# Layer normalisation of a graph kernel: centring by a product, squares on ScalarE, one scaling operation per chunk

### What is the reference?

```python
def _layernorm(x, axis=-1, eps=1e-05):
    m = jnp.mean(x, axis=axis, keepdims=True)
    v = jnp.var(x, axis=axis, keepdims=True)
    return (x - m) / jnp.sqrt(v + eps)
...
e = relu(_bn(edge_attr @ ee_w1 + ee_b1, ...)) @ ee_w2 + ee_b2
h = h + segment_sum(e, dst)
z = h + segment_sum(h[src], dst)
z = relu(_bn(z @ mlp_w1 + mlp_b1, ...))
z = relu(_bn(z @ mlp_w2 + mlp_b2, ...))
x = _layernorm(x + z, axis=-1)
```

### What does the change do?

TensorE multiplies the turned chunk by the matrix I - 1/128, in place of the identity, so that its rows arrive centred; this is a plain f32 product instead of a transpose. ScalarE squares the 512 columns into SBUF, VectorE sums the squares by row, ScalarE takes the root of sum/128 + eps, and VectorE takes the reciprocal and scales all chunks, each in one operation with a broadcast factor. ScalarE scales none any more. The new matrix is one more weight that is loaded at the start. The lists of stages are shorter.

```diff
             def _(pe):
-                def to_rows(c, s, n):
+                def center_rows(c, s, n):
                     pe.wait_ge(residual, c + 1)
-                    wait(pe, normed[s % 2], by_parity(c - BANKS, s))
-                    turn(pe, s, summed[:, s % 2, :], n).then_inc(turned2, 1)
+                    wait(pe, normed, c - (BANKS - 1))
+                    for k in range(PER):
+                        mm = pe.matmul(ps[0:n // PER, s, k * D:(k + 1) * D], summed[:, s % 2, k:n:PER], center[:],
+                                       start=True, stop=True)
+                    mm.then_inc(centered, 1)
...
                 def measure(c, s, n):
-                    dve.wait_ge(turned2, c + 1)
-                    for k in range(PER):
-                        ins = dve.bn_stats(ln_parts[0:q, s, k, :], ps[0:q, s, k * D:(k + 1) * D])
-                    ins.then_inc(ln_stat, 1)
-
-                def aggregate(c, s, n):
-                    for k in range(PER):
-                        ins = dve.bn_aggr(ln_out[0:q, s, k, :], ln_parts[0:q, s, k, :])
-                    ins.then_inc(measured, 1)
-                def invert_and_shift(c, s, n):
+                    dve.wait_ge(squared, c + 1)
+                    dve.tensor_reduce(ln_squares[0:q, s, :], by_row(squares[0:q, s % 4, :]), AX_X, ALU.add
+                                      ).then_inc(measured, 1)
+
+                def invert(c, s, n):
                     dve.wait_ge(rooted, c + 1)
-                    dve.reciprocal(ln_rstd[0:q, s, 0, :], ln_root[0:q, s, :]).then_inc(ln_inverse, 1)
-                    dve.wait_ge(ln_inverse, c + 1)
-                    dve.scalar_tensor_tensor(ln_rstd[0:q, s, 1, :], ln_out[0:q, s, :, 0], -1.0, ln_rstd[0:q, s, 0, :],
-                                             ALU.mult, ALU.mult).then_inc(ln_ready, 1)
+                    dve.reciprocal(ln_rstd[0:q, s, :], ln_root[0:q, s, :]).then_inc(inverted, 1)
                 def normalize(c, s, n):
-                    if s % 2 == 0:
-                        return
...
-                    for k in range(PER):
-                        ins = dve.tensor_scalar(staged_out[0:q, s % 4, k * D:(k + 1) * D],
-                                                ps[0:q, s, k * D:(k + 1) * D], ln_rstd[0:q, s, 0, k:k + 1],
-                                                ln_rstd[0:q, s, 1, k:k + 1], ALU.mult, ALU.add)
-                    ins.then_inc(normed[1], 2)
-
-                lagging(dve, [measure, aggregate, between, between, invert_and_shift, normalize], BANKS)
+                    dve.tensor_tensor(by_row(staged_out[0:q, s % 4, :]), by_row(ps[0:q, s, :]),
+                                      ln_rstd[0:q, s, :].unsqueeze(2).broadcast_to([q, PER, D]), ALU.mult
+                                      ).then_inc(normed, 1)
+
+                lagging(dve, [measure, between, invert, normalize], BANKS)
...
+                def square(c, s, n):
+                    act.wait_ge(centered, c + 1)
+                    wait(act, measured, c - 3)
+                    act.activation(squares[0:q, s % 4, :], ps[0:q, s, :], ACT.Square).then_inc(squared, 1)
...
-                def normalize(c, s, n):
-                    if s % 2:
-                        return
...
-                lagging(act, [relu] + 3 * [between] + [root] + 2 * [between] + [normalize], BANKS)
+                lagging(act, [relu, between, between, square, between, root], BANKS)
...
+        "center": laid(eye - np.float32(1.0 / D)),
```

More of the change, by code:

```diff
@@ L190, in build @@
         key = summed[:, 1, 0:DENSE * MIXED]
-        ln = sb("ln", [P, 8 * PER * 11])
+        ln = sb("ln", [P, 8 * PER * 3])
+        center = sb("center_sb", [P, P])
         src_dense = summed[:, 0, 0:DENSE * MIXED].bitcast(I32)
[L193 to L196, removed]
+        ln_squares, ln_root, ln_rstd = (ln[:, m * 8 * PER:(m + 1) * 8 * PER].rearrange("p (s k) -> p s k", s=8) for m in range(3))
         bits_of = [spare[:, k * DENSE * MIXED:(k + 1) * DENSE * MIXED].bitcast(I32) for k in (2, 3)]
@@ L213, in build @@
         root_ready, spread = sem("root_ready"), sem("spread")
-        WEIGHTS = 14 + 7
+        WEIGHTS = 15 + 7
         with nc.Block() as block:
@@ L244, in _ @@
                              (ee_w1bd, "ee_w1bd"), (low_rows[:], "low_rows"), (ee_w1, "ee_w1"), (ee_w2[:], "ee_w2"),
-                             (mlp_w1[:], "mlp_w1"), (mlp_w2[:], "mlp_w2"),
+                             (mlp_w1[:], "mlp_w1"), (mlp_w2[:], "mlp_w2"), (center[:], "center"),
                              (list_from[:], "list_from"), (iota, "iota")):
@@ L1127, in build @@
         xr_in, out_done = ([sem(f"{n}{s}") for s in range(4)] for n in ("xr_in", "out"))
[L1128 to L1131, removed]
+        relu2, residual, centered, squared, measured, rooted, inverted, normed = (
+            sem(n) for n in ("relu2", "residual", "centered", "squared", "measured", "rooted", "inverted", "normed"))
+        squares = table[:, 1, 0:4 * CHUNK].rearrange("p (s n) -> p s n", s=4)
         with nc.Block() as block:
@@ L1139, in store @@
                 def store(c, s, n):
-                    sp.wait_ge(normed[s % 2], by_parity(c, s))
+                    sp.wait_ge(normed, c + 1)
                     sp.dma_start(rows_of(a["out"], c, n), staged_out[0:n // PER, s % 4, :]).then_inc(out_done[s % 4], 16)
@@ L1152, in add_x @@
                     pool.wait_ge(xr_in[s % 4], uses(c, s % 4, 4) + 16)
-                    wait(pool, turned2, c - 1)
+                    wait(pool, centered, c - 1)
                     pool.tensor_tensor(summed[:, s % 2, 0:n], staged_relu[:, s % 4, 0:n], stage_x[:, s % 4, 0:n], ALU.add
@@ L1159, in _ @@
             def _(pe):
-                def to_rows(c, s, n):
+                def center_rows(c, s, n):
                     pe.wait_ge(residual, c + 1)
-                    wait(pe, normed[s % 2], by_parity(c - BANKS, s))
-                    turn(pe, s, summed[:, s % 2, :], n).then_inc(turned2, 1)
-                over_chunks(pe, to_rows, slots=BANKS)
+                    wait(pe, normed, c - (BANKS - 1))
[3 more added lines that the diff above has]
+                    mm.then_inc(centered, 1)
@@ L1166, in _, with by_row @@
+                over_chunks(pe, center_rows, slots=BANKS)
             @block.vector
             def _(dve):
+                def by_row(v):
+                    return v.rearrange("p (k d) -> p k d", k=PER)
                 def measure(c, s, n):
                     q = n // PER
-                    dve.wait_ge(turned2, c + 1)
-                    for k in range(PER):
-                        ins = dve.bn_stats(ln_parts[0:q, s, k, :], ps[0:q, s, k * D:(k + 1) * D])
-                    ins.then_inc(ln_stat, 1)
@@ L1176, in aggregate @@
-                def aggregate(c, s, n):
-                    q = n // PER
-                    dve.wait_ge(ln_stat, c + 1)
-                    dve.sem_inc(aggregating, 1)
-                    for k in range(PER):
-                        ins = dve.bn_aggr(ln_out[0:q, s, k, :], ln_parts[0:q, s, k, :])
-                    ins.then_inc(measured, 1)
-                def invert_and_shift(c, s, n):
+                    dve.wait_ge(squared, c + 1)
+                    dve.tensor_reduce(ln_squares[0:q, s, :], by_row(squares[0:q, s % 4, :]), AX_X, ALU.add
+                                      ).then_inc(measured, 1)
@@ L1193, in normalize @@
                 def normalize(c, s, n):
-                    if s % 2 == 0:
-                        return
                     q = n // PER
-                    dve.wait_ge(ln_ready, c + 1)
+                    dve.wait_ge(inverted, c + 1)
                     dve.wait_ge(out_done[s % 4], uses(c, s % 4, 4) + 16)
-                    for k in range(PER):
-                        ins = dve.tensor_scalar(staged_out[0:q, s % 4, k * D:(k + 1) * D],
-                                                ps[0:q, s, k * D:(k + 1) * D], ln_rstd[0:q, s, 0, k:k + 1],
-                                                ln_rstd[0:q, s, 1, k:k + 1], ALU.mult, ALU.add)
@@ L1213, in relu @@
                                    bias=bn_col[:, 1, 3:4], scale=bn_col[:, 1, 1:2]).then_inc(relu2, 1)
+                def square(c, s, n):
+                    q = n // PER
+                    act.wait_ge(centered, c + 1)
+                    wait(act, measured, c - 3)
+                    act.activation(squares[0:q, s % 4, :], ps[0:q, s, :], ACT.Square).then_inc(squared, 1)
                 def root(c, s, n):
@@ L1217, in root @@
                     act.wait_ge(measured, c + 1)
-                    act.activation(ln_root[0:q, s, :], ln_out[0:q, s, :, 1], ACT.Sqrt, bias=eps[0:q, :]
+                    act.activation(ln_root[0:q, s, :], ln_squares[0:q, s, :], ACT.Sqrt, bias=eps[0:q, :], scale=1.0 / D
                                    ).then_inc(rooted, 1)
-                def normalize(c, s, n):
-                    if s % 2:
-                        return
[L1225 to L1232, removed]
```

(4 more changed lines are left out.)

### What did one profiled run look like?

The page is one execution under the profiler, slowest core; times in us unless marked ns, Lnnn a source line. Parts: engine busy times, 40 slices in busy tenths (PEclk is TensorE's granted clock), DMA queues, the critical chain, the costliest instruction groups (busy, mean ns, idle before and its releaser), DMA issues. The chain is left out here.

```text
span 2324.8 us, 55619 instructions
## 1 busy us (share of the span) xinstructions
PE 2059.9 (89%) x15440; PEld 1628.0 (70%) x15440; DVE 1773.5 (76%) x3584; ACT 942.7 (41%) x1653; POOL 1683.8 (72%) x1682
## 2 busy tenths in 40 slices
PE   5699999999966999999999999999999999999573
PEld 5699999999934666666666676667666666666332
DVE  7799999999897776777767777777767677776278
ACT  0022222222263444444444444444444444444176
POOL 3188888888786777777777777777777777777313
PEclk7799999999997999999999999999999999999685
DMA  6433333333261211111111111111111111111115
GB/s 201 135 100 106 102 106 102 108 99 108 88 206 50 55 53 54 54 53 54 53 54 53 54 53 54 54 53 54 53 54 53 54 53 54 54 53 54 29 41 180
DMA packets 86972, 177.25 MB, mean 76 GB/s; under 512 B 36763, under 2 KB 38443, under 8 KB 86629
## 3 DMA queue, kind: packets, MB, share of 16 engines
q1 hardware_dynamic: 45647, 97.33, 13.9%
q0 software_dynamic: 37792, 77.47, 12.1%
q10 hardware_dynamic: 3393, 1.19, 0.2%
HBM read 163.08 MB, written 12.80 MB: 76 GB/s over the span
## 5 line engine op out<-in xcount | busy, mean ns | idle before, releaser
L819 POOL DMA_INDIRECT table<-h_scratch,idx x1181 | 1115.0, 944 | 365.3 <-issue 358.4
L949 DVE TENSOR_TENSOR table<-ps,keys 128x480 bf16<-128x480 f32 x1200 | 766.6, 652 | 54.4 <-PE ps L844 53.5
L909 ACT CAST counts_even<-ps 128x480 bf16<-128x480 f32 x600 | 334.8, 558 | 405.3 <-PE ps L844 404.9
L857 PE MATMUL ps<-table 128*128 128x384 bf16 x2400 | 496.5, 331 | 0.0
L857 PE MATMUL ps<-table,counts_even 128*128 128x384 bf16 x2400 | 494.7, 329 | 0.0
L909 ACT CAST table<-ps 128x480 bf16<-128x480 f32 x600 | 334.9, 558 | 382.2 <-PE ps L844 378.4
L844 PE MATMUL ps<-table 128*128 128x240 bf16 x2400 | 449.8, 270 | 26.4 <-DVE table L949 22.1
L588 PE MATMUL ps<-table 128*128 128x96 f32 x3328 | 415.6, 278 | 0.0
L868 PE MATMUL ps<-table 128*128 128x64 f32 x2362 | 302.8, 280 | 112.4 <-DMA table<-h_scratch,idx 112.4
L868 PEld LDWEIGHTS ps<-table 128*128 128x128 f32 x2362 | 295.3, 198 | 149.3 <-issue 142.1
L588 PEld LDWEIGHTS ps<-table 128*128 128x128 f32 x3328 | 389.6, 193 | 0.0
(11 more groups left out here) (152 smaller groups left out, 1380.7 us busy)
## 6 DMA issues: line engine op xcount, KB each, us to landing
table<-in_edges_t SPq DMA_DIRECT2D x416, 128.0 KB, 2.5
table<-h_scratch,idx POOLq DMA_INDIRECT x1181, 2.5
table<-in_edges SPq DMA_DIRECT2D x26, 512.0 KB, 4.6
table<-in_x_t SPq DMA_DIRECT2D x48, 256.0 KB, 2.8
h_scratch<-table SPq DMA_DIRECT2D x24, 256.0 KB, 2.0
out<-table SPq DMA_DIRECT2D x24, 256.0 KB, 2.0
table<-in_dst_mixed SPq DMA_DIRECT2D x1, 841.5 KB
table<-in_dst_groups SPq DMA_DIRECT2D x1, 832.0 KB
```

The source lines that it names most:

```text
L819: pool.indirect_dma_start(near_rows[:, u, t * D:(t + 1) * D], None, h_dram, bass.IndirectOffsetOnAxis(ap=idx[:, v, at + t:at + t + 1], axis=0)
L857: mm = pe.matmul(ps[:, PACK_BANKS[v], 0:SPLITS * D], counts[(v * LISTS + c) % 2][:, b, :], h_split[:, j * SPLITS * D:(j + 1) * SPLITS * D] ...
L909: act.copy(counts[(v * LISTS + c) % 2][:, :, 2 * k * NARROW:2 * (k + 1) * NARROW].rearrange("p b (t w) -> p b t w", t=2), ps[:, LIST_BANKS ...
L949: dve.tensor_tensor(match[:, k], ps[:, 0, 0:LIST_COLS].unsqueeze(1).broadcast_to([P, 2, LIST_COLS]), keys[:, v, c, 2 * k:2 * k + 2].unsque ...
```

### How fast was the old version?

| | |
|---|---|
| median of 3 runs | 2326.51 us |
| profiled execution | 2326.82 us |
| its span | 2324.8 us |
| VectorE busy | 1773.5 us (76%) |
| ScalarE busy | 942.7 us (41%) |
| TensorE busy | 2059.9 us (89%) |
| chain of work that ended last, largest line | GpSimd's sum (L1154), 1% |

### What was predicted before the run?

VectorE was taken to bound the last stage, then ScalarE or TensorE at 1.95 us a chunk. 6 us from pace and some 2 us from lag, part kept back by DMA load, gave 2318 us, between 2311 and 2325.

### What happened to the run time?

Run time stayed within half a per cent, down by 0.35%.

| | before | after |
|---|---|---|
| median (7 runs each) | 2327.08 us | 2318.16 us |
| range | 2323.85 to 2327.91 us | 2316.70 to 2320.73 us |
| ratio, with 95% interval | | 0.9965 (0.9953 to 0.9976) |
| profiled execution | 2326.82 us | 2316.77 us |
| its span | 2324.8 us | 2314.9 us |

The kernel is 0.35% faster, 8.9 us by the medians. In the traces the stage takes, from the start of its first relu to the end of its last scaling, 62.8 us before (2254.22 to 2317.05) and 54.5 us after (2253.51 to 2308.01).

What follows compares the result with a forecast made beforehand.

Steps and rivals of the forecast that it cites:

- VectorE binds the stage before: Last stage, kernel before: VectorE, busy for 29.76 of 32 us, sets the pace at 2.2 us a chunk.
- A shorter lag gives some 2 us more: End of last stage: last chunk lags less behind the first, three VectorE steps in place of five, some 2 us more gained.
- ScalarE's 1.80 us a chunk, or TensorE just behind it, bounds the stage at 1.95 us: Last stage after the change: ScalarE's relu, square and root, or TensorE, set about 1.95 us a chunk with the waits.
- A product takes 0.38 us for its load at half clock, 2.0 us a chunk: TensorE, last stage: f32 weight load 0.38 us at half clock, four 1.5 us, about 2.0 us a chunk with the last product.
- 24.4 x (2.2 - 1.95) is 6 us: Last stage: 24.4 chunks, each going from 2.2 to 1.95 us, save 6 us.
- Products of 3 us a chunk make the stage 15 us longer: Strongest opposite case: f32 products at twice the price hold both summed buffers, 2341 us; slower by over 0.2% had chance 0.08.

### Why was the prediction right in its number and wrong in its reasons?

Forecast were 2318 us within 2311 to 2325 us and a gain; measured were 2318.16 us and a ratio of 0.9965. Two of the steps behind it failed, in opposite ways, so that the number is in part luck.

The main cause of the gain is the shorter list of stages on VectorE, which brings its scaling from five steps behind its first work on a chunk to three. With only that undone, two empty steps put back into the list of the changed kernel, it took 2329.27 us, a ratio of 1.0005 (0.9996 to 1.0015) to the kernel before: all the gain was gone. Its stage took 64.0 us, where it takes 62.8 before and 54.5 after the change. VectorE's smaller work counts for little beside the new product: with its reduction done twice, which brings its busy time to 1.85 us a chunk (31.30 us for 16.9 chunks) against 2.05 us before (29.50 us for 14.4), the changed kernel still took 2319.38 us. The old work with the shorter list was not run.

"Drain" below is the time from the end of the last product (or transpose) to the end of the last scaling, and the time from the first product to the end of the last is that of 24.4 chunks.

- **VectorE binds the stage before: half right.** VectorE's work did count: with transposes in place of the product, so that no row is centred, a second reduction a chunk raised the time from 2310.32 to 2316.85 us. But with VectorE's smaller work, transposes, and VectorE's list as long as before, the kernel still took 2320.66 us with no compute engine busy for more than 22.80 of 32 us (ScalarE). The chain of waits there goes round in a loop: scaling, store, the load behind that store in SyncE's queue, sum, transpose or product, square, reduction, next scaling. A chunk took 2.13 us in that kernel, against 2.22 us before; VectorE's 29.76 busy us of 32 before hid that a loop of nearly the same pace ran beside it.
- **A shorter lag gives some 2 us more: the step that failed.** I priced it as a later drain at the end of the stage. It shortens the rounds of the loop: two steps were worth 9 to 11 us with the product (0.40% by the ratios, 2329.27 to 2318.16 us by the medians) and 10 to 11 us with transposes (2320.66 to 2310.32 us). In the traces with the product, 8.0 us of this lie between the first product and the end of the last (54.1 against 46.1 us), and only 1.6 us in the drain (5.7 against 4.1 us), which is what I had priced.
- **ScalarE's 1.80 us a chunk, or TensorE just behind it, bounds the stage at 1.95 us: the second of the two engines, nearly the right pace.** TensorE binds, at 1.88 us: 45.09 us of back-to-back work for 24 chunks. ScalarE's durations overlap (four relus of 0.80 us took 2.93 us), and with transposes in place of the product it did the same work at 1.57 us a chunk (38.3 us for 24.4), busy for 26.17 of 32 us.
- **A product takes 0.38 us for its load at half clock, 2.0 us a chunk: the size was near, not the ground for it.** The clock rose to 1.00, and a product takes two passes in place of one. Its weights lie 16 bytes apart, and each pass takes 0.329 us of load and 0.235 us from pass to pass. The price was real: with transposes put back the kernel took 2310.32 us, a ratio of 0.9924 where the full change has 0.9965, so the product gave back about half of what the rest had won.
- **24.4 x (2.2 - 1.95) is 6 us: mis-sized.** From the first product or transpose to the end of the last the stage took 50.1 us before and 46.1 us after, 4.0 us, or 2.05 and 1.89 us a chunk. The 2.2 us came from 53 us between VectorE's first and last work; in the trace these lie 57.1 us apart (2259.70 to 2316.77), drain included. The drain fell from 8.4 to 4.1 us, and these 4.3 us, where 2 were forecast, made up for the pace.
- **Products of 3 us a chunk make the stage 15 us longer: did not come.** They took 1.88 us a chunk. The forecast's own figures would make that 24.4 x (3 - 2.2) = 19.5 us, not 15.

By ratios to before, one thing at a time and in this order: the smaller work on VectorE and ScalarE, with VectorE's list still long, 0.9972; with the product as well 1.0005; with the shorter list as well 0.9965. That is -0.28%, +0.33% and -0.40%, or about -6.5, +7.7 and -9.3 us. Each ratio is known to about 0.1%, so the first and the last are not clearly of different size, and another order could share the gain out otherwise.

Left open: which resource closes the loop. The chain goes through SyncE's queue, but putting the stores two steps later in the kernel before gained nothing (2329.21 us, ratio 1.0011) and seems to have moved the wait to the staging slots, so queue, slots and PSUM banks were not told apart. Open too is what holds the kernel with transposes and the short list: its DMA engines were busy for 0.89 of the stretch. That side-by-side weights would win back the product's price was not shown either: the kernel that had them took 2323.56 us, as GpSimd then needed 2.13 us for each sum.

### What carries over to other kernels?

When an engine is 90% busy, follow the chain of waits through its stretch before calling it the bound: if the chain passes through loads and queues, a loop of stages may run at almost the same pace, and the number of steps between first and last work on a chunk can then be a price for every chunk, not only for the drain. Count how many chunks one round of that loop holds, and divide its latency by them. When a transpose becomes a real f32 product, price its passes and the layout of its weights anew, and do not add up durations of an engine whose records overlap.

### What was not expected of the hardware?

- A weight load of the product's 128 f32 columns took 192 ns where the columns lay side by side and 329 ns where they were 16 bytes apart, both at a granted clock of 1.00. The Trainium skill, "SBUF — State Buffer", section "Door 1: The DMA port swizzle", describes lines of 16 bytes and a penalty for each access that goes to a new one; these two loads agree with it in direction.
- At a granted clock of 0.50, at the start of the stage, the same two layouts loaded alike, with medians of 333 ns side by side and 329 ns 16 bytes apart. So the higher clock shortened the load only where the columns lay side by side. The transposes of the kernel before, whose columns are 16 bytes apart too, loaded in 221 ns (195 to 231) at 0.50, so the step between columns does not make every load as slow. The loads at 0.50 (min/median/max ns), side by side and then 16 bytes apart:

```profile
L1163 PEld LDWEIGHTS ps<-center_sb,summed x16: 288/333/339, 2257.6 to 2261.1; 128*128 128x128 f32 x16
...
L1161 PEld LDWEIGHTS ps<-center_sb,summed x14: 307/329/330, 2257.8 to 2260.8; 128*128 128x128 f32 x14
```

- The granted clock stayed at 0.50 through the stage with transposes, also where they kept TensorE busy for 22.27 of 32 us. With the product it was 1.00 from 2262 us on, after back-to-back products since 2257.76 us.
- An f32 product of 128 columns took two recorded passes, and a transpose of the same shape one: 192 and 96 records for 24 chunks of four.
